# Four graph layers on one core: zero products dropped, second layer's first tile alternated, third and fourth layer reordered, last chunk halved

## The diff under test

- First layer: the products of zeros that opened the PSUM banks go; the first real product of each bank has the start flag.
- Second layer: the first row tile's turns and products alternate on TensorE; VectorE makes its remainders between the masks of the second tile.
- Third layer: the first adj half of the next chunk is put ahead of the last att half on TensorE. The copies of the att rows (RE) and the last affine step of the sigmoid go from VectorE to ScalarE, and several VectorE steps of a chunk's end are moved.
- Fourth layer: the halves of the first two chunks are crossed (`order3`): the first chunk's last two come after the second chunk's first two. VectorE makes the six remainders that GpSimd made.
- Fourth layer, last chunk: its 512 columns are summed as two parts of 256, each in its own banks; the first part's rows are made while the second part is summed, and the output is stored in two.

```diff
...
 
                 t, c = pairs0[n]
                 pe.wait_ge(low0, n + 1)
-                if t == 0:
-                    if c == NC - 1:
-                        pe.wait_ge(gw_made, 1)
-                    for b in range(2):
-                        pe.matmul(PS[:, 2 * c + b, :], zeros[:, :], UH[:, 0:2, :].rearrange("p t d -> p (t d)"),
-                                  start=True, stop=False)
+                if t == 0 and c == NC - 1:
+                    pe.wait_ge(gw_made, 1)
                 for r in range(2):
                     pe.wait_ge(features0, t + r + 1)
                     for i in range(TC):
                         ml = AL[c][:, t + r, cols]
                         for k, (m, u) in enumerate(((mh, UH), (mh, UL), (ml, UH))):
                             last = pe.matmul(PS[:, 2 * c + i // 2, (i % 2) * D:(i % 2) * D + D],
-                                             m, u[:, t + r, :], start=False,
+                                             m, u[:, t + r, :],
+                                             start=(t + r == 0 and k == 0 and i % 2 == 0),
                                              stop=(t + r == NT - 1 and k == 2 and i % 2 == 1))
                 last.then_inc(done0, 1)
 
...
             pe.wait_ge(job_dve, len(jobs))
             for c in range(NC):
                 score(1, c)
-            for g in range(NU):
-                turn(0, g)
-            for g in range(NU):
-                weigh(0, g)
+            turn(0, 0)
+            turn(0, 1)
+            weigh(0, 0)
+            turn(0, 2)
+            weigh(0, 1)
+            turn(0, 3)
+            weigh(0, 2)
+            weigh(0, 3)
             for t in range(2, NT):
                 tile(t)
             pe.wait_ge(masked, NT * NC)
...
                 high(t - 1, 1)
                 keep(t, 1)
                 high(t - 1, 2)
+                if t == 1:
+                    high(0, 3)
                 exponent(t, t % 2)
-                high(t - 1, 3)
+                if t > 1:
+                    high(t - 1, 3)
                 keep(t, 2)
                 keep(t, 3)
                 if t >= 3:
...
             weight_rows(0, 0)
             steps.wait()
             v.wait_ge(bias_added1, NT)
-            for c in range(NC):
-                mask(1, 1, c)
+            mask(1, 1, 0)
+            low(0, 0, 0)
+            mask(1, 1, 1)
+            low(0, 0, 1)
+            mask(1, 1, 2)
+            mask(1, 1, 3)
             row_max(1, 1)
+            low(0, 0, 2)
             node_attention()
             row_scale(0, 0)
-            for g in range(NU):
-                low(0, 0, g)
+            low(0, 0, 3)
             mask_bias(2, 0, 1)
             weight_rows(1, 1)
             row_scale(1, 1)
...
+        half_summed = sem("half_summed")
+        HC = CW // 2
+        HT = TC // 2
+        LAST3 = NC - 1
         N_W2 = 16 * 9
+        order3 = [(0, h) for h in range(NH - HJ)] + [(1, h) for h in range(HJ)] + \
+                 [(0, h) for h in range(NH - HJ, NH)] + [(1, h) for h in range(HJ, NH)] + \
+                 [(c, h) for c in range(2, NC) for h in range(NH)]
+        place3 = {ch: p for p, ch in enumerate(order3)}
+        B3 = NC * NH
 
         @parts.sync
...
             eng.wait_ge(half_high, c * NH + h + 1)
             eng.tensor_tensor(ML2[:, h % HS, :, :], raw, MH2[:, h % HS, :, :].bitcast(F32),
                               ALU.subtract).then_inc(half_low, 1)
 
+        def low_half3(v, p):
+            c, h = order3[p]
+            v.wait_ge(half_high, B3 + p + 1)
+            v.tensor_tensor(ML2[:, p % HS, :, :], ring[:, HJ * h:HJ * h + HJ, :],
+                            MH2[:, p % HS, :, :].bitcast(F32), ALU.subtract).then_inc(half_low, 1)
+
         @parts.gpsimd
         def _(pool):
-            for c in range(1, NC):
-                inverse_roots(pool, TC, c - 1, var2, roots2)
-            pool.wait_ge(half_low, NC * NH + 2)
-            for h in range(2, NH - 1):
-                low_half(pool, C3, h, ring[:, HJ * h:HJ * h + HJ, :])
-            inverse_roots(pool, TC, NC - 1, var2, roots2)
-            for h in range(NH - 1, NH):
-                low_half(pool, C3, h, ring[:, HJ * h:HJ * h + HJ, :])
             for c in range(NC):
+                inverse_roots(pool, TC, c, var2, roots2)
+            for c in range(LAST3):
                 inverse_roots(pool, TC, c, var3, roots3)
+            for i in range(2):
+                inverse_roots(pool, HT, LAST3 + i, var3, roots3)
 
         def high_half(act, c, h):
             act.wait_ge(half_loaded[h % HS], (c * 2 + h // HS) * 16 + 16)
...
 
             def tanh_mix(c):
                 act.wait_ge(mix_in, c + 1)
-                act.activation(RA[:, :, :], RA[:, :, :], ACT.Tanh, scale=0.5).then_inc(mix_tanh, 1)
+                act.activation(RA[:, :, :], RA[:, :, :], ACT.Tanh, scale=0.5).then_inc(mix_bent, 1)
+                act.wait_ge(mix_bent, c + 1)
+                act.activation(RA[:, :, :], RA[:, :, :], ACT.Copy, scale=0.5, bias=0.5).then_inc(mix_tanh, 1)
+
+            def copy_att_rows(c, j):
+
+                act.wait_ge(rows_out2, c * TC + j + 1)
+                if c:
+                    act.wait_ge(mix_in, c)
+                act.activation(RE[:, j, :], PS[:, 6 + j % 2, 0:D + 1], ACT.Copy).then_inc(att_rows_read, 1)
 
             split_high(act, 0, normed1, high2)
...
                 c, h = u // NH, u % NH
                 if c and h == 0:
                     copy_a(c - 1)
-                if c and h == 2:
+                slot(u)
+                if c and h == 1:
                     copy_e(c - 1)
-                slot(u)
+                if c and 3 <= h < 3 + TC:
+                    copy_att_rows(c - 1, h - 3)
                 if c == 0 and h == 6:
                     copy_left(act, 3)
                 if c and h == NH - 2:
...
             copy_a(NC - 1)
             copy_e(NC - 1)
             split_high(act, 0, normed2, high3)
-            high3_half(0, 3)
+            high3_half(3)
+            copy_att_rows(NC - 1, 0)
+            copy_att_rows(NC - 1, 1)
             split_high(act, 1, normed2, high3)
+            copy_att_rows(NC - 1, 2)
+            copy_att_rows(NC - 1, 3)
             split_high(act, 2, normed2, high3)
             tanh_gates(NC - 1)
-            high3_half(0, 4)
+            high3_half(4)
             tanh_mix(NC - 1)
-            for h in range(5, NH):
-                high3_half(0, h)
+            for p in range(5, NH):
+                high3_half(p)
             split_high(act, NU - 1, normed2, high3)
 
             def copy_a3(c):
-                act.wait_ge(adj_done, c * NH + NC * NH + NH)
+                act.wait_ge(adj_done, B3 + place3[c, NH - 1] + 1)
...
-                copy_a3(c - 1)
-                for h in range(3, NH):
-                    high3_half(c, h)
-
-            chunk3(1)
-            for c in range(2, NC):
-                chunk3(c)
-            copy_a3(NC - 1)
+            for p in range(NH, NC * NH):
+                high3_half(p)
+                for c in range(NC - 1):
+                    if p == place3[c, NH - 1] + 3:
+                        copy_a3(c)
+
+            def copy_half3(i):
+
+                act.wait_ge(half_summed, i + 1)
+                act.wait_ge(rows_out3, LAST3 * TC)
+                for k in range(DK):
+                    act.activation(TAH[:, k, i * HC:i * HC + HC], PS[:, half_bank(i) + k, 0:HC],
+                                   ACT.Copy).then_inc(copied_a, 1)
+
+            copy_half3(0)
+            copy_half3(1)
+
+        def half_bank(i):
+
+            return 0 if i else 2 * LAST3
 
         def left_rows(pe, c):
...
                 adj(c, 7)
                 att(c, 5)
                 att(c, 6)
+                if c < NC - 1:
+                    adj(c + 1, 0)
                 att(c, 7)
 
             left_rows(pe, 1)
...
                 adj(0, h)
                 if h == 6:
                     left_rows(pe, 3)
-            for h in range(4, NH):
+            for h in range(4, NH - 1):
                 att(0, h)
+            adj(1, 0)
+            att(0, NH - 1)
             pe.wait_ge(w2_split, 2)
             pe.wait_ge(left_copied, NC)
 
             def chunk(c):
-                adj(c, 0)
                 adj(c, 1)
                 adj(c, 2)
                 rows(c - 1, 0)
...
                     for k in range(DK):
                         fc = slice(k * P, k * P + P)
                         for n, (u, m) in enumerate(((UH, MH2), (UH, ML2), (UL, MH2))):
-                            last = pe.matmul(PS[:, c * 2 + k, :], u[:, jt, fc], m[:, h % HS, r, :],
+                            last = pe.matmul(PS[:, c * 2 + k, :], u[:, jt, fc], m[:, p % HS, r, :],
                                              start=(jt == 0 and n == 0), stop=(jt == NT - 1 and n == 2))
                 last.then_inc(adj_done, 1)
+
+            def adj3_half(h, i):
+
+                p = place3[LAST3, h]
```

(214 more changed lines are left out.)

24 lines of the change are left out of this document (10 added, 14 removed).

## The computation

```python
def L0(x, adj, W, b):
    dis = (adj.sum(axis=1) + EPS) ** (-0.5)
    return (dis[:, None] * adj * dis[None, :] @ x) @ W.T + b

def L1(x, adj, weight, bias, node_w, edge_w):
    node_att = softmax(x @ node_w, axis=0)
    h = x @ edge_w
    e = jnp.where(adj > 0, h @ h.T, NEG_BIG)
    return adj * (node_att * softmax(e, axis=1)) @ (x @ weight) + bias

def L2(x, adj, W_sa, a_sa, W_gcnb, b_gcnb, Wa, ba, Wb, bb):
    type_sum = adj @ x
    attn_a = sigmoid(concatenate([type_sum, x], axis=1) @ Wa.T + ba)
    attn_b = sigmoid(concatenate([type_sum, x], axis=1) @ Wb.T + bb)
    h = x @ W_sa
    scores = (h @ a_sa[0, :256])[:, None] + (h @ a_sa[0, 256:])[None, :]
    e = where(adj != 0, exp(-leaky_relu(scores, 0.01)), 0.0)
    x_a = (e / (e.sum(axis=1, keepdims=True) + 1e-05)) @ h
    return sigmoid(attn_a * x_a + attn_b * (adj @ (x @ W_gcnb) + b_gcnb))

def L3(x, adj, W, b):
    return adj @ (x @ W.T + b)

for layer in (L0, L1, L2, L3):
    x = layernorm(x + layer(x, adj))
```

## The kernel as it stood

| | before |
|---|---|
| time, median of 3 runs (range) | 694.25 us (694.0 to 696.7) |
| the profiled execution's own time | 695.13 us |
| its span in the trace, mean granted clock of TensorE | 693.3 us, 0.985 |
| TensorE matmuls busy | 650.1 us (94%) |
| VectorE busy | 574.5 us (83%) |
| ScalarE busy | 382.6 us (55%) |
| GpSimd busy | 144.2 us (21%) |
| stretch 27 to 150 us (first layer): TensorE busy | 119.46 of 123.00 us |
| stretch 180 to 345 us (second layer): TensorE busy | 163.53 of 165.00 us |
| stretch 599 to 665.1 us (fourth layer): TensorE busy | 66.10 of 66.10 us |
| last sum of the fourth layer ends, last store is issued | 680.5 us, 690.0 us |
| the eight products of zeros (line 488) | 2.6 us |

### Its profile

The page is one execution under the profiler, slowest core; times in us unless marked ns, Lnnn a source line. Parts: engine busy times, 40 slices in busy tenths (PEclk is TensorE's granted clock), DMA queues, the critical chain, the costliest instruction groups (busy, mean ns, idle before and its releaser), DMA issues.

```text
span 693.3 us, 10424 instructions
## 1 busy us (share of the span) xinstructions
PE 650.1 (94%) x3936; PEld 573.8 (83%) x3936; DVE 574.5 (83%) x1034; ACT 382.6 (55%) x603; POOL 144.2 (21%) x144
## 2 busy tenths in 40 slices
PE   6799999998999999999998889999999998899994
PEld 5699999987899999999876668887887876688883
DVE  2775579698688899999999999899899889775773
ACT  3478543244355656566699878677668343334320
POOL 0121321153033333434334000010010036100000
PEclk9999999999899999999999999999999999999998
DMA  8999531000212222313332332123212353345400
GB/s 312 381 399 363 176 123 46 1 1 23 101 62 101 83 87 97 122 62 122 123 99 64 97 115 91 61 64 108 73 61 62 142 183 108 136 144 194 149 30 30
DMA packets 37632, 83.10 MB, mean 120 GB/s; under 512 B 3152, under 2 KB 9936, under 8 KB 34512
## 3 DMA queue, kind: packets, MB, share of 16 engines
q1 hardware_dynamic: 37584, 82.46, 34.3%
HBM read 80.35 MB, written 2.10 MB: 119 GB/s over the span
## 4 chain that ended last, share of the span: by engine, by line
PE 61%; DVE 25%; issue 7%; ACT 2%; DMA 2%; SPq 1%; POOL 0%; DVEq 0%; POOLq 0%; ACTq 0%
PE PS L497 14%; PE PS L834 10%; PE PS L160 10%; PE PS L1546 9%; PE PS L174 6%; PE PS L805 6%; PE PS L822 3%; DVE Zacc L1661 3%; DVE EL L1597 2%; DVE EM L1589 2%; DMA ring<-adjT 2%; DVE ML L1256 2%; DVE ring L998 1%; DVE WL L1009 1%; DVE UL L1288 1%
## 5 line engine op out<-in xcount | busy, mean ns | idle before, releaser
L1256 DVE TENSOR_TENSOR ML<-ring,MH 128x1024 fp32r<-128x1024 f32 x58 | 71.7, 1239 | 18.1 <-ACT MH L1342 17.5
L201 POOL TENSOR_TENSOR rstd<-rstd,mhalf 128x4 f32<-128x4 f32 x12 | 16.0, 1331 | 320.4 <-DVE rstd L196 320.4
L900 ACT ACTIVATE WH<-PS 128x512 fp32r<-128x512 f32 x64 | 37.8, 593 | 73.1 <-PE PS L822 73.1
L834 PE MATMUL PS<-UH,WH 128*128 128x256 f32 x256 | 76.2, 298 | 0.3 <-DVE WL L1009 0.3
L497 PE MATMUL PS<-UH,MH 128*128 128x256 f32 x256 | 73.5, 287 | 0.2 <-DVE UL L564 0.2
L834 PE MATMUL PS<-UH,WL 128*128 128x256 f32 x256 | 73.3, 286 | 0.0
L834 PE MATMUL PS<-UL,WH 128*128 128x256 f32 x256 | 73.2, 286 | 0.0
L497 PE MATMUL PS<-UL,MH 128*128 128x256 f32 x256 | 73.2, 286 | 0.0
L497 PE MATMUL PS<-UH,AL 128*128 128x256 f32 x256 | 73.2, 286 | 0.0
L1342 ACT ACTIVATE MH<-ring 128x1024 fp32r<-128x1024 f32 x32 | 33.8, 1060 | 54.3 <-PE PS L1546 45.6
L970 POOL TENSOR_TENSOR row_dots<-X,GW 128x256 f32<-128x256 f32 x64 | 51.8, 840 | 49.6 <-DVE X L1043 45.3
(11 more groups left out here) (190 smaller groups left out, 1912.1 us busy)
## 6 DMA issues: line engine op xcount, KB each, us to landing
ring<-adjT SPq DMA_DIRECT2D x20, 1024.0 KB, 5.2
ring<-adj SPq DMA_DIRECT2D x16, 1024.0 KB, 4.8
ring<-adjT SPq DMA_DIRECT2D x32, 512.0 KB, 3.8
A<-adjT SPq DMA_DIRECT2D x12, 1024.0 KB, 11.0
A<-adj SPq DMA_DIRECT2D x8, 1024.0 KB, 13.2
X<-x SPq DMA_DIRECT2D x4, 512.0 KB, 10.2
out<-X SPq DMA_DIRECT2D x4, 512.0 KB, 5.0
bias<-b SPq DMA_DIRECT2D x3, 128.0 KB, 4.6
```

Source lines behind the costliest of these rows:

```text
L834: last = pe.matmul(PS[:, 6 + t % 2, 0:D], w[:, jt, :], u[:, jt, :], start=(jt == 0 and n == 0), stop=(jt == NT - 1 and n == 2))
L900: act.activation(WH[:, UJ * g:UJ * g + UJ, :].rearrange("p t i -> p (t i)"), PS[:, 4 + g % 2, :], ACT.Copy).then_inc(turned_high, 1)
L1256: eng.tensor_tensor(ML2[:, h % HS, :, :], raw, MH2[:, h % HS, :, :].bitcast(F32), ALU.subtract).then_inc(half_low, 1)
```

## Forecast, written ahead of the run

TensorE, busy 650.1 of 693.3 us, was taken to bound the kernel. The terms 3.5 + 4 + 5 + 1.8 + 1.2 summed to 15.5 us, taken as 14.5 because some becomes VectorE waits: 679.8 us, range 674 to 687.

## On the chip

The kernel now needs 2.6% less time.

The changed kernel takes 676.81 us (median of 4 runs, 674.89 to 679.49) against 694.74 us (694.0 to 696.7): a ratio of 0.974, 95% interval 0.9698 to 0.9783. The forecast was 679.8 us, 674 to 687.

What follows compares the result with a forecast made beforehand.

Steps and rivals of the forecast that it cites:

- Second layer's first tile: Second layer's start: alternating turns and products, with two remainders pulled forward, cuts the WL wait and slow clock; about 3.5 us.
- Third layer: Chunk boundaries: crossing adjacency and attention halves and moving copies and an affine step to ScalarE gives about 1.3 us each, 4 in all.
- Transition to the fourth layer: Fourth layer's start: six splits move from GpSimd to VectorE, whose own work shrinks equally; two second-chunk halves fill TensorE's gap; about 5 us.
- Products of zeros: First layer: dropping all eight products of zeros, about 1.9 us at their issue spacing, returns 1.8 us.
- Tail: Kernel's end: the TAL wait of 2.08 us and half the last rows move under the other half's sums; 1.2 us.
- The way to a slower end: Fourth layer's start: six splits, 7.3 us, lie whole on VectorE's chain and crossing gains nothing; about 698 us; slower's chance 0.03.

## Review

### Why the prediction came out near, and where it missed

The main cause of the measured 17 to 18 us is that TensorE stopped waiting for VectorE where one stage hands over to the next. Its waits for four kinds of VectorE's remainders fell from 19.4 to 6.8 us in all: WL of the second layer's weights, EL and TEL of the third layer's att halves and sums, and UL of the fourth layer's features. Behind the three longest of them before, 3.7, 2.2 and 3.6 us, the granted clock had also fallen, to 0.50 from 175 to 180 us and to 0.66 from 405 to 410 and from 590 to 595 us; in the changed kernel it is 1.00 from 165 to 185 us and in the stretches that answer to the other two.

In spans, 693.3 to 676.1 us, the second layer's first tile gave 4.8 us, the third layer 7.1, the transition to the fourth layer 6.8, and the tail 0.6; the first layer lost 1.5, in an execution where the clock fell there, and 0.6 was lost elsewhere. The prediction named these places and summed them to 15.5 us, of which it took 14.5. That the total came near is in part luck: three of its terms were too small, by 1.3, 3.1 and 1.8 us, and two too large, by up to 1.8 and by 0.6 us.

**Second layer's first tile: predicted 3.5 us, measured 4.8.** Turns and products alternate, and two remainders move forward between the masks. With the old order back (and the products of zeros, which lie in the first layer) the way from the second layer's first products to its third tile grew by 3.9 us, 3.4 of them left at the layer's end. The mechanism is that of the prediction: the wait for the remainders fell from 3.7 to 1.0 us, and the clock of 0.83 in the 20 us around it is now 1.00. In the run with the old order the wait was 3.7 us again but that clock 0.91, so part of the 4.8 us belongs to a deeper fall of the clock in the one execution of before.

**Third layer: predicted 4 us, measured 7.1.** The mechanism held, and the size was off. Predicted were 1.3 us at each of three boundaries; the two middle chunks gained about 1.9 us each (one went from 53.31 to 51.36 us), and the way to the first chunk's rows 3.1 us. About 1.5 of these 3.1 us belong to the clock in the one execution of before: after a wait of 2.20 us for EL the next 48 products took 13.01 us, at a clock that fell to 0.66.

```profile
404.42 13.01 PE PS L160 x48
```

```profile
405.00:410.00 5.00, 5.00 (x16) 3.96 (x15) 5.00 (x7) 2.12 (x3) 0.00 (x0) 0.66 0.16 47
```

With the old order back in the changed kernel the wait is 2.20 us again, but the clock stays at 1.00 and the same products take 11.46 us:

```profile
401.20 11.46 PE PS L160 x48
```

Which part of the change does it was not settled by the forecast, which named the new order and the relief of VectorE together. With only the old order back the way from the second layer's small products to the fourth layer's second chunk of rows lost 3.1 us, and a middle chunk took 52.26 us; with only the copies and the affine step back on VectorE a middle chunk stayed at 51.36 us and 1.3 us were lost, at the layer's end. So the new order alone removes all idle time of a middle chunk, while VectorE's relief without it removes about half. That VectorE is busy 50.34 of 51.36 us did not matter once TensorE had other work at the boundary. Both together were not put back.

**Transition to the fourth layer: predicted 5 us, measured 6.8; the reason was wrong in part.** The prediction let VectorE's own work shrink by just what six more remainders ("splits") cost, and gave the gain to two halves of the next chunk that fill the gap. In fact VectorE's chain itself became shorter. From the layer's first product to the end of the last features took 24.0 us before and 18.3 us in the changed kernel, though VectorE took over six splits of 1.22 us, three of which fall in this stretch. A subtraction had taken 3.4 us beside GpSimd's splits instead of 1.2, and four normalisations 3.4 instead of 1.4. Before:

```profile
574.80 0.48 PE L1546 MATMUL PS<-MH,UH 128*128 128x512 f32 x1
...
586.61 3.36 DVE L1288 TENSOR_TENSOR UL<-X,UH 128x1024 fp32r<-128x1024 f32 x1
...
593.03 3.44 DVE L207 TENSOR_SCALAR X<-X,mv,rstd 128x256 f32<-128x256 f32 x4 [1.12 <-POOL rstd L201]
597.59 1.23 DVE L1288 TENSOR_TENSOR UL<-X,UH 128x1024 fp32r<-128x1024 f32 x1 [1.13 <-ACT UH L1283]
```

The changed kernel:

```profile
564.82 0.48 PE L1597 MATMUL PS<-MH,UH 128*128 128x512 f32 x1
...
574.21 1.22 DVE L1308 TENSOR_TENSOR UL<-X,UH 128x1024 fp32r<-128x1024 f32 x1
...
579.39 1.38 DVE L207 TENSOR_SCALAR X<-X,mv,rstd 128x256 f32<-128x256 f32 x4 [0.90 <-POOL rstd L201]
...
581.89 1.23 DVE L1308 TENSOR_TENSOR UL<-X,UH 128x1024 fp32r<-128x1024 f32 x1
```

With only the six splits back on GpSimd the last features came after 23.0 us, so 4.7 of the 5.7 us are theirs. With only the crossing undone the transition took 1.1 us more; with only the six splits back on GpSimd 2.3 us more; with both undone 6.1 us more, and the kernel took 683.77 us in all. So the crossing, which the prediction credited, is worth 3.8 us while GpSimd splits and 1.1 us when it does not. Each part covers most of what the other leaves, and neither of the single runs shows what the pair is worth. Of the 6.1 us, 4.5 are waits. The rest goes with a clock that fell to 0.67 from 570 to 575 us, which it did not in the single runs.

The Trainium skill, in SBUF — State Buffer, section "Who interferes with whom", says that a VectorE instruction with two inputs in SBUF contends with a GpSimd instruction that reads SBUF, and that the port pair they share is an exclusive lock. The trace agrees: 1.22 us alone and 3.43 us beside splits, of which a single one takes GpSimd 2.4 us.

**Products of zeros: predicted 1.8 us, measured about 1 us at the same clock and nothing over all traces.** The prediction took 1.9 us of TensorE's work as 1.8 us of time because TensorE looked busy there. But four of the eight products lie ahead of VectorE's second column sums, which TensorE needs at about 44 us and which ended only 0.4 us ahead of it (43.3 and 43.7 us in the kernel before):

```profile
42.62 0.69 DVE L544 TENSOR_TENSOR TT<-TT 128x512 f32<-128x512 f32 x1
...
43.74 0.95 PE L464 MATMUL PS<-ones,TT 128*128 128x1 f32 x8
```

Without the zeros TensorE arrives early and waits 1.9 us for those sums in five of the six traces of the changed kernel and its variants, where with the zeros it waited 0.95 us in one and not at all in another. The other four products lie behind the sums, 0.9 us at their issue spacing. The second layer's first products started at 145.15 and 145.87 us with the zeros. Without them they started at 144.27 to 144.99 us in the three traces where the clock held at 45 us, and at 146.61 to 146.78 us in the three where it fell, the profiled one of the changed kernel among them.

**Tail: predicted 1.2 us, measured 0.6.** The first half's rows were to be made under the second half's sums. Their remainders came late: at 659 to 662 us VectorE was still normalising the chunk before and adding the last chunk's bias, so TensorE waited 1.44 us. For the second half VectorE was free, but ScalarE's copy and VectorE's remainders follow the last sum one after the other, and TensorE waited 1.26 us: 2.7 us together against 2.08 before. The tail was not run by itself; this is read from the trace.

**The way to a slower end** was that six splits lengthen VectorE's chain by 7.3 us. The chain became 5.7 us shorter.

### What to carry to other kernels

When two changes both fill the same gap, undo them singly and together: here the single losses, 1.1 and 2.3 us, add to 3.4 us, and the pair is worth 6.1. Before work is handed to a second engine, look at how long the first engine's instructions take beside it: six splits on GpSimd cost VectorE more here than making them itself. Work that is dropped from a busy engine gives time only where the chain runs through that engine: TensorE was busy 5.00 of 5.00 us from 40 to 45 us, but VectorE's column sums were ready only 0.4 us before it needed them, and the four products dropped ahead of that point could give no more.

### What the runs showed of the hardware

The spread of the changed kernel's runs, 674.89 to 679.49 us, goes with the mean granted clock, 0.997 in the fastest and 0.989 in the slowest. One place where it falls can be read from the traces of the changed kernel and its five variants without the products of zeros. In all traces TensorE's 16 feature products follow the column sums at about 45 us. Of these six, three show them like this one of the changed kernel, behind a wait of 1.90 us:

```profile
44.53 1.05 PE L463 MATMUL PS<-ones,TT 128*128 128x1 f32 x8 [1.90 <-DVE TT L539]
45.45 5.39 PE L450 MATMUL PS<-W0T_sb,A 128*128 128x256 f32 x16
```

In the other three, and in both traces with the zeros (the kernel before, and the changed one with them put back), the same 16 products take 3.70 us. The windows from 45 to 50 us show granted clocks of 0.66 and 1.00, a mean over the two levels, 1.2 and 2.4 GHz. Without the zeros the second layer's first products then start at 146.61 to 146.78 us or at 144.27 to 144.99 us. So this one dip is worth about 2 us, more than several of the parts of this change, and a difference of that size in a median is better read in its own stage. Why the clock fell in some of these executions and not in others stays open: a wait of 1.9 us at 44 us was there in both kinds. The three in which it fell had also waited longer for the first column sums, at 24 us: 1.78 to 2.04 us, against 1.57 us or less in the other five traces. No run tested whether that decides it.
